# One Trainium2 core, a four-layer image network: every step of the order by hand gets its own time, and the tap spectra become steps of it

## The chip, the core and the metric

The kernel runs on one core of a Trainium2 chip, in one launch. The metric is the device time in microseconds (us). Three runs of the kernel before gave a median of 3265.92 us (3261.18 to 3271.21). A difference of about 0.3% is the least that can be told from no change for this kernel.

The core has five instruction streams that matter here: PE (TensorE, the matmuls), ACT (ScalarE), DVE (VectorE), POOL (GpSimd) and SP (SyncE), which issues nearly all DMA transfers. Each works through its own list strictly in order. Between them there are only semaphores, so an instruction that waits holds up everything behind it on its engine.

## The reference

Eight images of 96 x 56 x 56 go through four layers, each a residual one:

```
x = x + conv_attention(group_norm(x))                      # layer 0
x = x + depthwise3x3(group_norm(x), weights from mean(x))  # layer 1
t = t + fft_block(layer_norm(t)); t = t + ffn(layer_norm(t))      # layer 2
t = t + linear_attention(layer_norm(t)); t = t + ffn(layer_norm(t))  # layer 3
# conv_attention: q, k, v = 1x1 conv of x; a 7x7 convolution over (q*scale, k) gives
#   49 scores for each pixel and head; softmax over the 49; they weigh the 7x7 neighbours of v
# fft_block: linear to 192, relu, FFT over the 3136 tokens, a complex diagonal, relu, inverse FFT, linear
# ffn: 96 -> 384 -> 96, its operands rounded to an 8-bit float
```

## The kernel before, in words

**Layer 0 in spectra.** The 7x7 convolution that makes the scores is done along one image axis in the frequency domain, so its weights are needed as spectra of the 49 taps. These are computed once, in a loop ahead of everything else: for each tap PE makes two matmuls into one of four banks (L784), ACT writes the scaled high half of the result (L1090), DVE the low half (L1378, the remainder of the rounding to 16 bits). A bank is free again after DVE. SP then writes both halves to HBM (`taps_hat`, L546), and a row of biases into the spectra's tile (L550). All engines count up a semaphore `finished`; SP waits for four of them and releases the streams by `begin`. Only then does any engine start on the images.

**One image in three streams.** The *image stream* is layer 0. It has: the group norm `gn0` of the next image; V by matmuls (L806) and the turn of the image (L814, transposes); row transforms (L822); `project` to q and k spectra (L833); `scores` (L852), 30 frequencies in ten chunks of three, 21 matmuls to a frequency. Each chunk needs its piece of the spectra in one of two buffers, filled by `taps_load` (L564). ACT evicts a chunk, SP stores it to HBM (`scores_store`, L574), and three `scores_return` read all of it back in another layout. Then 14 units of two row pairs follow: `row_idft` (L862), softmax on DVE, ACT and POOL, `probs_store` into a band in HBM (L608), `band_load`, `values` (L873) and, for every second unit, `proj` (L882). The *first stream* is layer 1 and half of layer 2: `gn1` (L1420 on DVE, as for gn0), the small network of the depthwise weights (`mlp`, L908), nine taps of the depthwise convolution on DVE (L1544), `xtr`, then seven groups of `tokens` (L917), layer norm, `xt2` (L925), `hidden` (L934), `dft_y` (L942), a trip through HBM (`row_store`, `column_load`), eight groups of dft_x, mix and idft_x (L953, L963), and seven of `turn` (L986) and `idft_y` (L994). The *second stream* is the first FFN, layer 3 and the second FFN (L1004, L1014, L1024, L1185 on ACT, L1258), and last `y_store` (L662), the DMA that writes the image's result.

**What sets the order.** `schedule()` yields one list of steps; each engine keeps those that are its own, in that order. Before, a stream is a row of slots with assumed costs (`COST`, else 0.5 or 1.0). The image stream of image s starts at time s and lasts 1.0, the first stream starts at s + 1 and lasts 1.0, the second at s + 2 and lasts 0.84. So while image s has its layer 0, image s - 1 has its first stream and image s - 2 its second. `taps_load` of chunks 2 to 9 has no slot: `scores_store` of chunk n issues the load of chunk n + 2 behind its own DMA, and so behind its wait for ACT's eviction of chunk n.

## Time and profile before

| | |
|---|---|
| median of three runs | 3265.92 us |
| the profiled execution | 3274.48 us, its span 3272.5 us |
| PE busy | 2360.9 us, 72% of the span |
| DVE, ACT, POOL busy | 1669.4 (51%), 1466.8 (45%), 952.4 us (29%) |
| chain that ended last | PE 38%, DMA 20%, DVE 12%, ACT 10%, POOL 8%, issue 8%, SP's queue 4% |
| idle of PE ahead of the scores (L852) | 145.2 us, most of it for the load of the spectra |

The page is of one execution. Busy shares are a mean over parts that differ: in the first of 40 slices PE is half busy and POOL not at all, in the last six PE has its lowest clock. The steady part, in which three images are in work, repeats eight times less the start and the end, and a change in it counts as often. A line of the chain tells which work or wait ended last at that place; a line of the waits tells what an engine stood still for. "<- issue" is a wait for which the profile shows no releaser.

### The profile page before, as it was taken

The numbers are of one execution on the slowest core, as the hardware profiler recorded it, in microseconds if no ns is written. First come the engines' busy times: TensorE is split into PE (matmuls) and PEld (weight loads), VectorE is DVE, ScalarE is ACT, GpSimd is POOL, SyncE is SP. The second block draws the span as 40 slices with busy tenths as digits, with TensorE's granted clock in tenths as the row PEclk, the third lists the DMA queues.
The fourth block names the chain that finished last, engine by engine and source line by source line (L and its number), as shares of the span: only waits on it lengthen the run. The fifth ranks groups of instructions, "written<-read, shape, count | busy, mean of one in ns | idle before, by whom it ended". The sixth has DMA issues, their size and how long they took to land.

```text
span 3272.5 us, 51624 instructions
## 1 busy us (share of the span) xinstructions
PE 2360.9 (72%) x18248; PEld 1717.7 (52%) x18248; DVE 1669.4 (51%) x4552; ACT 1466.8 (45%) x3110; POOL 952.4 (29%) x1509
## 2 busy tenths in 40 slices
PE   5464577787778776886778777877688777637756
PEld 1053366456655564655655565566465655316624
DVE  7711251457356644646464736473465546463443
ACT  6520113334455444635463535444463545245554
POOL 0000101016331443226221722163223522272142
PEclk9997778798889887988898988989798888757755
DMA  2345636761565266435555266525652555302100
GB/s 101 129 127 134 193 111 140 189 190 53 135 167 174 74 154 155 140 119 134 129 162 158 80 129 184 157 80 136 164 150 90 150 120 157 117 1 67 39 1 15
DMA packets 318362, 401.10 MB, mean 123 GB/s; under 512 B 242254, under 2 KB 283484, under 8 KB 288732
## 3 DMA queue, kind: packets, MB, share of 16 engines
q1 hardware_dynamic: 318108, 397.81, 44.9%
q8 instruction: 148, 2.42, 0.3%
q14 instruction: 106, 0.87, 0.1%
HBM read 322.22 MB, written 75.50 MB: 122 GB/s over the span
## 4 chain that ended last, share of the span: by engine, by line
PE 38%; DMA 20%; DVE 12%; ACT 10%; POOL 8%; issue 8%; SPq 4%; ACTq 0%; DVEq 0%; POOLq 0%
DMA bands<-arena 6%; PE bank L873 6%; DMA arena<-bands 6%; PE bank L852 5%; DMA arena<-taps_hat 4%; ACT arena L1185 4%; PE bank L963 4%; POOL second_ln_scale L739 3%; DVE arena L1378 3%; PE bank L942 2%; DMA arena<-scores_hat 2%; PE bank L953 2%; PE bank L934 2%; SPq L608 2%; POOL second_ln_shift L742 2%
## 5 line engine op out<-in xcount | busy, mean ns | idle before, releaser
L852 PE MATMUL bank<-arena 128*98 128x168 f16 x5040 | 454.0, 251 | 145.2 <-DMA arena<-taps_hat 72.2
L852 PEld LDWEIGHTS bank<-arena 128*98 128x98 f16 x5040 | 429.3, 134 | 167.8 <-issue 85.8
L873 PE MATMUL bank<-arena 128*32 128x224 f32 (+1 forms) x3264 | 360.9, 488 | 151.7 <-DMA arena<-bands 151.7
L873 PEld LDWEIGHTS bank<-arena 128*32 128x32 f32 x3264 | 173.9, 131 | 348.6 <-issue 341.6
L756 POOL CAST arena<-arena 128x512 fp8e5<-128x512 f16 x336 | 231.9, 703 | 317.5 <-DVE arena L1636 316.1
L1266 ACT ACTIVATE arena<-bank 128x512 f16<-128x512 f32 x336 | 194.7, 595 | 212.7 <-PE bank L1014 124.1
L1185 ACT ACTIVATE arena<-arena,second_ln_shift,second_ln_scale 128x96 fp8e5<-128x96 f32 (+1 forms) x672 | 257.6, 458 | 67.7 <-POOL second_ln_shift L743 67.7
L1544 DVE SCALAR_TENSOR_TENSOR arena<-arena,taps 96x3136 f32<-96x3136 f32 x72 | 249.6, 3467 | 0.2
L1014 PE MATMUL bank<-arena,ff_w1q 96*128 96x512 fp8e5 x336 | 141.5, 449 | 128.8 <-ACT arena L1258 102.9
L739 POOL TENSOR_TENSOR second_ln_scale<-second_ln_scale,kept 128x4 f32<-128x4 f32 x168 | 224.6, 1337 | 14.0
L1138 ACT ACTIVATE arena<-bank 96x224 f32<-96x224 f32 x112 | 39.3, 351 | 415.8 <-PE bank L873 415.8
L1636 DVE TENSOR_SCALAR arena<-arena,ff_b1q 128x512 f16<-128x512 f16 x336 | 134.1, 415 | 158.8 <-POOL arena L756 82.5
L714 POOL TENSOR_TENSOR arena<-arena,inv 112x294 f32<-112x294 f32 x112 | 91.1, 814 | 419.2 <-DVE inv L1497 419.1
L738 POOL TENSOR_SCALAR second_ln_scale<-second_ln_mean_var 128x4 f32<-128x4 f32 x168 | 38.6, 230 | 577.9 <-DVE second_ln_mean_var L1569 575.0
L963 PE MATMUL bank<-w2s,arena 96*112 96x96 f32 x928 | 127.0, 297 | 37.9 <-DVE arena L1611 37.0
L963 PEld LDWEIGHTS bank<-w2s,arena 96*112 96x112 f32 x928 | 116.2, 206 | 62.0 <-DVE arena L1611 59.9
L1594 DVE SCALAR_TENSOR_TENSOR arena<-bank,nid,arena 96x224 f32<-96x224 f32 (+1 forms) x128 | 53.8, 421 | 171.8 <-ACT arena L1219 171.2
L738 POOL TENSOR_SCALAR first_ln_scale<-first_ln_mean_var 128x4 f32<-128x4 f32 x56 | 12.7, 226 | 417.4 <-DVE first_ln_mean_var L1569 417.2
L862 PE MATMUL bank<-arena,kept 121*112 121x294 f32 x224 | 94.2, 510 | 49.3 <-DMA arena<-scores_hat 47.8
L1014 PEld LDWEIGHTS bank<-arena,ff_w1q 96*128 96x128 fp8e5 x336 | 32.0, 105 | 184.6 <-ACT arena L1258 117.4
L1566 DVE BATCH_NORM_STATS2 second_ln_stats<-arena 128x6 f32<-128x96 f32 x672 | 121.5, 242 | 1.0
L953 PE MATMUL bank<-arena 112*96 112x112 f32 x928 | 120.5, 291 | 0.0
(197 smaller groups left out, 5014.8 us busy)
## 6 DMA issues: line engine op xcount, KB each, us to landing
arena<-bands SPq DMA_DIRECT2D x112, 1344.0 KB, 6.2
arena<-taps_hat SPq DMA_DIRECT2D x80, 1029.0 KB, 7.0
scratch<-arena SPq DMA_DIRECT2D x224, 96.0 KB, 2.3
arena<-x_in SPq DMA_DIRECT2D x16, 1176.0 KB, 10.2
scores_hat<-arena SPq DMA_DIRECT2D x80, 192.9 KB
arena<-dft_x_in SPq DMA_DIRECT2D x56, 196.0 KB, 3.2
arena<-idft_x_in SPq DMA_DIRECT2D x56, 196.0 KB, 4.9
arena<-scratch SPq DMA_DIRECT2D x8, 1344.0 KB, 8.1
```

Of the source, the lines that this page charges most:

```text
L739: after(eng.tensor_tensor(scale, scale, par("minus_half"), ALU.pow))
L756: eng.tensor_copy(HQ[q % 2][:, m, :], Z16[j % 2], saturate=False).then_inc(up_done, 1)
L852: mm = eng.matmul(bank[0:2 * TAPS, 168 * i:168 * i + 168], WF[n % 2][:, low, i, ky, :], q[g % 2][:, at, :, ky:ky + H], start=(ky == 0 and ...
L873: mm = eng.matmul(bank[32 * h:32 * h + 32, 112 * i:112 * (i + n)], VT[:, PB * u + w - 1, 32 * h:32 * h + 32], BAND[u % 2][:, at:at + (n - ...
L953: mm = eng.matmul(bank[0:96, 112 * i:112 * i + 112], A1[:, at:at + 96], DXS[g % 2][:, i, :], start=True, stop=True)
L963: mm = eng.matmul(bank[0:112, 96 * i:96 * i + 96], XF[g % 2][half][:, i, :], w2s[:, half, :], start=(half == 0), stop=(half == 1 and k + i ...
L1014: eng.matmul(bank[:, :], w1q[FFN[n]][:, 128 * m:128 * m + 128], XQ[q % 2], start=True, stop=True).then_inc(s_full["a"], 1)
L1185: op = eng.activation(norm_tile(n, s, g)[:, t, 0:96], norm_in(n, g)[:, t, :], ACT.Identity, bias=ln_shift[part][:, at % 2, t:t + 1], scale ...
L1266: eng.activation(Y16[j % 2], rear.bank("up", s, i)[:, :], ACT.Identity).then_inc(s_emptied["a"], 1)
L1544: op = eng.scalar_tensor_tensor(out=picture, in0=XD[:, dy:56 + dy, dx:dx + 56], scalar=taps[:, t:t + 1], in1=picture, op0=ALU.mult, op1=AL ...
L1566: op = eng.bn_stats(ln_stats[part][:, at % 2, t, :], norm_in(n, g)[:, t, :])
L1636: eng.tensor_scalar(Z16[j % 2], Y16[j % 2], b1q[FFN[n]][:, m:m + 1], 0.0, ALU.add, ALU.max).then_inc(relu_done, 1)
```

## The change

1. Slots and costs are gone. Each step now has a *phase*, an offset in it and its arguments (`STEPS`); a phase has a start and a period (`PHASES`); images follow at 304.1 (`SAMPLE`). The sum of these numbers sorts all steps. They set only the order: no engine waits for a time.
2. The loop of tap spectra becomes the steps `taps_dft`, `taps_high`, `taps_low`, 49 times for image 0 alone, in phase `hat`, from 5.0 in steps of 0.90, among V, turn and row transforms of image 0 (phase `v`). They use banks 3 to 6, which the image stream does not. `finished` and `begin` are gone; some steps wait for `params_ready` in their place. DVE's remaining parameter work stands ahead of gn0.
3. The spectra are saved in three pieces (chunk 0, chunk 1, the rest), by SP at the first `taps_load`, with the bias row behind them.
4. `taps_load` of chunks 2 to 9 is a step of its own, ahead of the store that issued it before. It waits for PE's `scores` of the chunk that had the buffer, no longer for ACT's eviction of it.
5. Other steps stand in another order, and a few waits make explicit what the old order gave (`v_out` for the last `values` of the image before, `turn_out` for the last `row_idft`, `row_dft_out` for the last `proj`).

```diff
-    parts = [(-1.0, 1.0, 0, -1, list(pipeline(*next_image_slots(0))))]
-    for s in range(samples):
-        parts.append((s, 1.0, 0, s, list(image_slots())))
-        parts.append((s + FIRST_AT, FIRST_SHARE, 1, s, list(first_slots())))
-        parts.append((s + SECOND_AT, SECOND_SHARE, 2, s, list(second_slots())))
...
+SAMPLE = 304.1
+PHASES = dict(
+    v=(11.0, 3.60),
+    project=(47.7, 1.08),
+    scores=(55.8, 3.06),
+    chunk=(63.8, 8.70),
...
+    l1b=(366.7, 0.00),
+    taps9=(369.0, 5.00),
...
+    turn=(617.0, 6.04),
...
+    store=(972.2, 0.00),
+    hat=(5.0, 0.90),
...
+STEPS = dict(
+    v=[("v", -1.01, range(8))],
...
+    scores=[("scores", -0.94, range(30))],
...
+    mlp=[("l1", 22.19, [0]), ("l1b", 4.92, [1])],
...
+    turn=[("turn", -1.99, range(7))],
...
+    y_store=[("store", -1.71, [0])],
+    taps_load=[("v", 0.37, range(2)), ("chunk", -1.79, range(2, 10))],
+    taps_dft=[("hat", 0.00, range(49))],
...
+    for s in range(-1, samples):
+        for step, (phase, at, args) in ((step, place) for step, places_of in STEPS.items() for place in places_of):
+            start, period = PHASES[phase]
+            owner = s + 1 if step in NEXT else s
+            if 0 <= owner < (1 if step in ONCE else samples):
+                order += [(SAMPLE * s + start + period * n + at, len(order) + n, step, owner, i)
+                          for n, i in enumerate(args)]
+    for _, _, step, s, i in sorted(order):
+        yield step, s, i
...
-            eng.wait_ge(finished, 4)
-            for name in begin:
-                eng.sem_inc(begin[name], 1)
+
+            def taps_save():
+
+                eng.wait_ge(tap_low, TAPS)
+                for n0, n1, saved in ((0, 1, taps_saved[0]), (1, 2, taps_saved[1]), (2, CHUNKS, taps_saved[2])):
+                    for low in range(2):
+                        eng.dma_start(taps_hat[n0:n1, :, low].rearrange("n p m -> p n m"),
+                                      WHL[low].rearrange("p (n m) -> p n m", n=CHUNKS)[:, n0:n1]).then_inc(saved, 16)
+                eng.wait_ge(bias_row_ready, 1)
+                eng.wait_ge(bands_zero, 32)
+                eng.dma_start(ST[2 * TURN:2 * TURN + 1], bias_row).then_inc(bias_row_in, 16)
+                eng.wait_ge(bias_row_in, 16)
...
+                if s == 0 and n == 0:
+                    taps_save()
+                if s == 0 and n < 3:
+                    eng.wait_ge(taps_saved[n], 32)
...
-                if n + 2 < CHUNKS:
-                    taps_load(s, n + 2)
...
-            for t in range(TAPS):
+
+            def taps_dft(s, t):
+                if t == 0:
+                    eng.wait_ge(scales_ready, 1)
                 if t >= 4:
                     eng.wait_ge(tap_low, t - 3)
...
+                if s and g == 0:
+                    eng.wait_ge(c_full["d"], image.past("row_idft", s - 1, UNITS - 1))
```

**SP's list where an image's scores begin** (scores_hat<-arena is a store of a chunk, arena<-taps_hat a load of spectra, idft_x_in and dft_x_in are tables of the first stream). Before:

```order
L632 DMA arena<-idft_x_in 112x448 x2
L574 DMA scores_hat<-arena 98x6x84
L564 DMA arena<-taps_hat 128x4116
L574 DMA scores_hat<-arena 98x6x84
L564 DMA arena<-taps_hat 128x4116
L574 DMA scores_hat<-arena 98x6x84
L564 DMA arena<-taps_hat 128x4116
L574 DMA scores_hat<-arena 98x6x84
```

After:

```order
L698 DMA arena<-dft_x_in 112x448 x2
L736 DMA y_out<-arena 96x3136
L706 DMA arena<-idft_x_in 112x448
L638 DMA arena<-taps_hat 128x4116
L706 DMA arena<-idft_x_in 112x448
L650 DMA scores_hat<-arena 98x6x84
L638 DMA arena<-taps_hat 128x4116
L650 DMA scores_hat<-arena 98x6x84
L638 DMA arena<-taps_hat 128x4116
L650 DMA scores_hat<-arena 98x6x84
```

A load now stands ahead of the store that it followed, and `y_store` (y_out<-arena) of an older image stands right ahead of these loads; before, it stood among the last `band_load`s of an image.

**PE's list at the end of an image's scores** (98x168 scores, 64x168 `project`, 128x96 `tokens`, 97x128 `xt2`, 128x192 `hidden`, 128x384 `dft_y`, 97x97 `gram` of layer 3; x21 is one frequency). Before:

```order
L852 MATMUL bank<-arena 98x168 x21
L833 MATMUL bank<-arena,kept 64x168 x2
L917 MATMUL bank<-kept,arena 128x96 x4
L852 MATMUL bank<-arena 98x168 x21
L925 MATMUL bank<-kept,arena 97x128 x4
L852 MATMUL bank<-arena 98x168 x21
L934 MATMUL bank<-w1a,arena 128x192 x4
L852 MATMUL bank<-arena 98x168 x21
L833 MATMUL bank<-arena,kept 64x168 x2
L942 MATMUL bank<-arena,kept 128x384 x2
L1034 MATMUL bank<-arena 97x97 x14
L917 MATMUL bank<-kept,arena 128x96 x4
```

After:

```order
L903 MATMUL bank<-arena,kept 64x168 x2
L922 MATMUL bank<-arena 98x168 x42
L987 MATMUL bank<-kept,arena 128x96 x4
L922 MATMUL bank<-arena 98x168 x63
L987 MATMUL bank<-kept,arena 128x96 x4
L922 MATMUL bank<-arena 98x168 x21
L995 MATMUL bank<-kept,arena 97x128 x4
L922 MATMUL bank<-arena 98x168 x21
L1004 MATMUL bank<-w1a,arena 128x192 x4
L1104 MATMUL bank<-arena 97x97 x14
L1012 MATMUL bank<-arena,kept 128x384 x2
L987 MATMUL bank<-kept,arena 128x96 x4
```

Tokens now start after the 25th of 30 frequencies, before after the 19th, and the first `dft_y` (L942 before, L1012 after) stands behind the last of the scores.

**PE's list at the boundary of two images** (32x224 and 32x112 `values`, 58x96 the `turn` of the first stream, 64x384 `idft_y`, 96x448 `proj`, 128x96 V, 120x96 the turn of the next image). Before:

```order
L873 MATMUL bank<-arena 32x224 x9
L873 MATMUL bank<-arena 32x112 x3
L986 MATMUL bank<-kept,arena 58x96 x8
L882 MATMUL bank<-arena,kept 96x448
L994 MATMUL bank<-arena,kept 64x384 x2
L806 MATMUL bank<-kept,arena 128x96 x4
L814 MATMUL bank<-kept,arena 120x96 x4
L806 MATMUL bank<-kept,arena 128x96 x4
```

After:

```order
L943 MATMUL bank<-arena 32x224 x9
L943 MATMUL bank<-arena 32x112 x6
L1056 MATMUL bank<-kept,arena 58x96 x8
L875 MATMUL bank<-kept,arena 128x96 x4
L1064 MATMUL bank<-arena,kept 64x384 x2
L883 MATMUL bank<-kept,arena 120x96 x4
L1056 MATMUL bank<-kept,arena 58x96 x8
L943 MATMUL bank<-arena 32x224 x9
L943 MATMUL bank<-arena 32x112 x3
L875 MATMUL bank<-kept,arena 128x96 x4
L883 MATMUL bank<-kept,arena 120x96 x4
L952 MATMUL bank<-arena,kept 96x448
```

V of the next image now starts before the last `values`, and the first stream's `turn` and `idft_y`, which stood among the last units, are among V.

## Rows read from the trace of the kernel before

**Rows 1.** Chain that ended last, whole span: start us, length us, what

```profile
1079.79 3.70 DVE gn_stats L1420 x7
...
2838.79 3.70 DVE gn_stats L1420 x7
```

**Rows 2.** Windows: length; busy PE, PEld, DVE, ACT, POOL; clock; DMA; GB/s

```profile
1431.00:1471.00 40.00, 32.17 (x218) 25.86 (x217) 25.78 (x85) 20.35 (x44) 15.48 (x31) 0.83 0.15 51
...
1431.00:1780.00 349.00, 272.01 (x2261) 206.11 (x2261) 192.92 (x559) 169.59 (x382) 121.97 (x189) 0.88 0.51 137
```

**Rows 3.** Timeline of the start, all engines: start, length, engine, line, what, count

```profile
32.76 96.10 ACT L1090 ACTIVATE arena<-bank,tap_scale 128x420 f16<-128x420 f32 x49 [13.87 <-PE bank L784]
...
131.18 1.44 SPq L546 DMA_DIRECT2D taps_hat<-arena  x2
...
141.08 4.17 SPq L550 DMA_DIRECT2D arena<-arena  x1
...
159.45 3.19 POOL L701 MEMSET arena<- 96x3712 f32 x1 [156.40 <-SPq L556]
...
173.53 3.79 DVE L1420 BATCH_NORM_STATS2 gn_stats<-arena 96x6 f32<-96x448 f32 x7 [32.59 <-DMA arena<-x_in]
...
183.89 2.02 PE L806 MATMUL bank<-kept,arena 96*128 96x96 f32 x8 [4.43 <-ACT arena L1144]
...
190.42 0.57 ACT L1107 ACTIVATE arena<-bank 96x480 f32<-96x480 f32 x1 [0.99 <-PE bank L822]
...
207.46 9.50 PE L852 MATMUL bank<-arena 128*98 128x168 f16 x126
```

**Rows 4.** Line L852, the scores matmuls, in one steady sample

```profile
L852 PE MATMUL bank<-arena x630: 233/236/376, 1471.2 to 1578.9; 128*98 128x168 f16 x158
```

**Rows 5.** What PE waited for in that sample: us in total, times, longest

```profile
PE bank L852 <- issue: 8.5, 2, 4.4
...
PE bank L925 <- ACT arena L1185: 8.2, 7, 2.3
...
PE bank L852 <- DMA arena<-taps_hat: 7.9, 2, 4.5
...
PE bank L814 <- DVE arena L1461: 3.9, 1, 3.9
```

**Rows 6.** PE timeline of the same sample

```profile
1484.12 1.71 PE L852 MATMUL bank<-arena 128*98 128x168 f16 x21
...
1503.05 3.15 PE L852 MATMUL bank<-arena 128*98 128x168 f16 x21 [4.38 <-issue]
...
1538.06 0.69 PE L917 MATMUL bank<-kept,arena 96*128 96x96 f32 x4
...
1559.24 1.56 PE L942 MATMUL bank<-arena,kept 128*128 128x384 f32 x4
...
1594.02 1.32 PE L862 MATMUL bank<-arena,kept 121*112 121x294 f32 x2 [4.92 <-DMA arena<-scores_hat]
```

**Rows 7.** SyncE's DMA issues in the same sample

```profile
1496.15 0.46 SPq L564 DMA_DIRECT2D arena<-taps_hat  x1
...
1738.90 0.34 SPq L662 DMA_DIRECT2D y_out<-arena  x1
```

**Rows 8.** VectorE timeline: the first of nine depthwise taps

```profile
1460.87 3.48 DVE L1544 SCALAR_TENSOR_TENSOR arena<-arena,taps 96x3136 f32<-96x3136 f32 x1
```

**Rows 9.** GpSimd timeline: the same power operation, free and beside a tap

```profile
1469.82 1.04 POOL L739 TENSOR_TENSOR second_ln_scale<-second_ln_scale,kept 128x4 f32<-128x4 f32 x1
...
1488.54 4.07 POOL L739 TENSOR_TENSOR second_ln_scale<-second_ln_scale,kept 128x4 f32<-128x4 f32 x1
```

**Rows 10.** Chain at the last units of the sample

```profile
1744.74 7.12 DMA bands<-arena
...
1761.71 5.47 DMA bands<-arena
```

**Rows 11.** One group of the sample's lines: the turn's transposes

```profile
L986 PE MATMUL bank<-kept,arena 96*58 96x96 f32 x56 | 6.6, 265 | 0.0
```

More of the change, by code:

```diff
@@ L109, in k_range @@
     return KG * g, min(KG, K1 - KG * g)
-COST = dict(scores=2.6, tap=3.7, gn1_stats=4.0, gn0_stats=4.0, image=2.5, xtr=3.0, gram=2.5, next_image=2.5)
-UNIT, LAG = 8, 24
-def pipeline(*steps, each=0.5):
-    slots = {}
-    for first, period, name, args in steps:
-        for at, i in enumerate(args):
-            slots.setdefault(first + period * at, []).append((name, i))
-    for at in range(max(slots) + 1):
-        slot = slots.get(at, [])
-        yield max(each, sum(COST.get(name, 0.0) for name, _ in slot)), slot
@@ L195, in second_slots @@
-def second_slots():
-    norms = [(2, g) for g in range(7)]
-    yield from pipeline(
-        *ffn_steps(0, 0, 32), (36, 12, "stats", norms), (37, 12, "moments", norms),
-        (45, 12, "apply", norms), (119, 1, "gram", range(2)), (123, 4, "chain_out", range(5)),
-        (125, 4, "chain", range(1, 5)))
-    yield from pipeline(
-        (0, 12, "xt3", range(7)), (1, 12, "xt3_out", range(7)), (4, 12, "attend", range(7)),
-        (5, 12, "attend_out", range(7)), *ffn_steps(1, 7, 31), (90, 4, "out", range(7)), (91, 4, "out_out", range(7)),
-        (117, 1, "y_store", [0]))
+SAMPLE = 304.1
@@ L275, in back @@
     return divmod(at, per) if at >= 0 else None
-NORM_ORDER = {"first": [(0, g) for g in range(7)], "second": []}
-for _, slot in second_slots():
-    NORM_ORDER["second"] += [i for step, i in slot if step == "stats"]
-NORM_AT = {i: (part, at) for part, order in NORM_ORDER.items() for at, i in enumerate(order)}
-for step in ("moments", "apply"):
-    assert NORM_ORDER["second"] == [i for _, slot in second_slots() for name, i in slot if name == step]
-def norm_at(s, i):
-    part, at = NORM_AT[i]
-    return part, len(NORM_ORDER[part]) * s + at
 class Ring:
@@ L329, in hybrid_kernel, with norm_at @@
         steps_of_all = list(schedule(samples))
+        norm_order = {"first": [], "second": []}
+        for step, s, i in steps_of_all:
+            if step == "stats":
+                norm_order["first" if i[0] == 0 else "second"].append((s, i))
+        norm_places = {i: (part, at) for part, order in norm_order.items() for at, i in enumerate(order)}
+        def norm_at(s, i):
+            return norm_places[s, i]
         image = Ring(banks[0:3], image_jobs(steps_of_all))
@@ L481, in hybrid_kernel @@
         tap_low = semaphore("tap_low")
[L482 removed]
+        taps_saved = [semaphore(f"taps_saved{i}") for i in range(3)]
         zeroed = semaphore("zeroed")
@@ L1455, in values_in @@
                 b_v = par("b_v").rearrange("p (k c) -> p k c", k=3)
+                if s and g == 0:
+                    eng.wait_ge(c_full["a"], image.past("values", s - 1, UNITS - 1))
                 eng.wait_ge(c_full["d"], image.past("v", s, g))
```

287 lines of the change are left out of this document (181 added, 106 removed).

## The prediction

> **What bounds the kernel now.** I read the chain of waits first. Its gn_stats rows, one for each image, lie 351.8 us apart in the steady part: (2838.79 - 1079.79) / 5 [rows 1]. After the last of them 433.7 us follow to the end of the span of 3272.5. So a saving in the steady part counts some seven times, one in the preparation once. Next, the windows: in 349 us of a steady sample PE is busy 272.0 us, DVE 192.9, POOL 122.0, at a mean clock of 0.88 [rows 2]. PE is the nearest to full and still idles 77 us. The waits of PE say where: ahead of the scores matmuls 8.5 us without a named releaser and 7.9 for the load of spectra, 8.2 ahead of xt2 (L925) for ACT, 3.9 at L814 [rows 5]. The timeline of the start shows the other large piece: 207.46 us pass before the first scores matmul [rows 3], where in a steady sample 40 us of V's stage come ahead of it [rows 2, 4].
>
> **The preparation: -12 us.** Before, ACT works off 49 taps from 32.76 for 96.10 us, 1.96 each; SP saves at 131.18; DVE's remaining parameters end at 141.08, where the bias row is issued; the barrier opens at 159.45; gn0 starts at 173.53, V at 183.89, scores at 207.46 [rows 3]. After, parameters cost DVE 141.08 - 131.18 = 9.9, so they are ready at 42.7, and gn0 to V takes 183.89 - 173.53 = 10.4: V can start at 53. The taps share ACT and DVE with image 0's V, turn and row transforms. They are the longer chain: 96.1 us, plus 14 of ACT's evictions at 0.57 [rows 3], makes 8, plus 2 for DVE's last: 53 + 106 = 159. The save and the bias row took 159.45 - 131.18 = 28.3; I keep that, since the store of all ten chunks still precedes the bias row, and SP waits for it: 187. The first load takes 6.9 (issued 1496.15, its matmuls at 1503.05 [rows 6, 7]): 194 against 207.46, -13, of which I take 12. The first tap stands right behind gn0's matmuls in PE's list, so the start of 53 is firm. If the bias row passes the save instead of queueing behind it, the load waits for one chunk of ten, and some 23 more are saved: lower bound -36. Upper bound 0, if each eviction between the taps costs ACT a full round trip over PE.
>
> **Loads of spectra: -8 a period.** The 30 frequencies last from 1471.2 to 1578.9 [rows 4], 3.59 us each. 16.4 us of that are waits for spectra (8.5 + 7.9 [rows 5]). Behind a wait the 21 matmuls take 3.15 us, otherwise 1.71 [rows 6]; with four such waits the clock could cost 4 x 1.44 = 5.8 more. A load now waits for PE alone, not for ACT's eviction and the store. So the scores could gain 0 to 22 us.
>
> PE's wait between bursts at the lower clock is what the Trainium skill describes in "TensorE: Matmul & The Clock Gate", section "HAM oscillation — how this bites in real kernels": a matmul loop that stands for its DMA is throttled again each time. The 3.15 against 1.71 agrees; by that rule the saving would be the whole 22.
>
> I take 8, for another chain arrives. In the new table the second `mlp` stands at 366.7 + 4.92 - 304.1 = 67.5, just behind the fifth frequency (67.1), where before it stood ahead of `project`. The first depthwise tap thus moves from 1460.87 [rows 8] to about 1471.2 + 5 x 3.6 = 1489, 28 us later. Tokens came 77 us after it, at 1538.06 [rows 6]; with the taps closer together I estimate about 1550 (1567 with nothing gained). The last frequency now stands behind the first xt2. The first dft_y came 21.2 us after the first tokens (1559.24), xt2 earlier than that [rows 6]: scores end by about 1571, not 1579, so -8.
>
> **xt2: -3 a period.** Its 8.2 us for ACT's norms are in seven waits [rows 5]. Moved to behind the scores they stand among other work, and I expect a third of it to go. Bounds 0 and -8.2.
>
> **`y_store`: -2.** At 1738.90 [rows 7] this transfer of 1.2 MB stood ahead of the band loads, and the chain has one of 7.12 us there and one of 5.47 later [rows 10]: 1.65 for one load, 3.3 if two are hit. Ahead of the spectra it can delay their load by as much, which lies in the bound of the term above.
>
> **V and turn: +1.** V's stage is PE's: 32.2 busy of 40 us [rows 2]. `turn` (6.6 us of matmuls [rows 11]) and `idft_y`, taken as much again, leave the units, where PE waits for bands anyway, for this stage: +13. They fill its idle 7.8, and with that the wait of 3.9 at L814 [rows 5]; the clock of 0.83 in this stage [rows 2] has room for the rest. Bounds +9 and -4.
>
> **Costs taken as nothing.** The explicit waits repeat what the queues' order gave; behind `v_out` stands DVE's whole list, but the last `values` that it waits for stands close to it in PE's list. The parameter waits hold once. `first_read` moves to later loads, with the whole scores stage as its cover; if that goes, it costs a load, 7 us.
>
> **The sum.** A period: -8 - 3 - 2 + 1 = -12, and six steady ones: -72. Image 0's scores, where ACT and SP have nothing else to do: -5 (five loads by about 1). The first period with two streams: -6. The tail, where image 7's `turn` meets the second stream earlier: -5. With the preparation -100. Against the profiled execution's 3274.5 that is 3174.5; the median of the runs is 8.6 below that execution, so 3166.
>
> **Rivals.**
> B, all waits go. Scores, xt2, y_out and L814 give their bounds: 22.2 + 8.2 + 3.3 + 3.9 = 37.6 a period, 226 in six, and the preparation 36: about 3274.5 - 226 - 36 - 8 (start and end as above, halved) - 8.6 = 2996. For it: idle of PE is 77 us, so all of this is there. Against it: the later taps.
>
> C, the depthwise chain paces the sample. Tokens come at 1567, dft_y at 1588; the scores gain nothing, and neither does xt2. The preparation, image 0 and y_out are left: -12 - 5 - 6 x 1 = -23, so 3243. Close to it a case in which the preparation gains nothing either, evictions and taps waiting for each other in turn: 3257 to 3275.
>
> D, slower. In SP's list the first `row_store` (434.1 + 19.84 - 304.1 = 149.84 in the table) stands ahead of the last `scores_return` (150.69). It waits for dft_y's eviction. If tokens come at 1567 and dft_y at 1588, the return is issued at 1590, and the first row_idft, which came 1594.02 - 1578.9 = 15.1 after the scores [rows 4, 6] and waited 4.92 of it for this return, comes at about 1605: +11 a sample. Six of these, less 29 (12 + 5 + 2 x 6): 3274.5 + 66 - 29 - 8.6 = 3303. It decides from about 1578 for dft_y; each 1 us beyond is 1 us a sample.
>
> What would bring D about is on POOL: a norm operation takes 1.04 us alone and 4.07 beside a tap [rows 9]. The taps and the norms of the second stream, which share the scores stage as before, are now also close to the norms of the tokens.
>
> The Trainium skill has this in "SBUF — State Buffer", section "Who interferes with whom": DVE's second pair of ports is GpSimd's, and one locks the other out. The rows agree. It speaks for D, and by it nine taps would cost the norms up to 9 x 3 us.
>
> **How the numbers follow.** Main case 0.50 (3120 to 3215), B 0.22, C 0.10, no gain at all 0.06, D 0.12. 0.3% is 9.8 us, about what a measurement here can tell from no change. Faster by more: main, B and nearly all of C, 0.81. Within: 0.07. Slower: 0.12. The range from 3015 to 3260 leaves out the lowest part of B and all of D.
>
> **What would show it.** First scores matmul at about 194. gn_stats rows about 340 apart. Waits of the scores for spectra near nothing, and in their place a wait of xt2 or tokens on DVE's taps at the end of the scores. `row_store` issued before the last store of the scores, or else D. The prediction is wrong if the distance of gn_stats rows has not shrunk, or if the last frequency is followed by dft_y without any wait: then B.

## The result and the profile after

The changed kernel takes 3003.24 us (median of four runs, 2999.72 to 3020.09). Runs of the kernel before beside it gave 3268.57. The ratio is 0.9196 with a 95% interval of 0.9151 to 0.9241: 265 us or 8.0% faster. I had forecast 100 us and 3166, with a range from 3015 to 3260. The time lies just below the range, next to rival B's 2996. The profiled execution after took 3020.09 us, the longest of the four; its span is 3018.2.

The page's busy times of the changed kernel (busy us, share of the span, instructions):

```profile
PE 2281.2 (76%) x18248; PEld 1664.4 (55%) x18248; DVE 1663.9 (55%) x4552; ACT 1457.0 (48%) x3110; POOL 950.8 (32%) x1509
```

PE does the same 18248 matmuls in 80 us less: its clock was higher (mean 0.866, before 0.835). The other 175 us of the span are idle time that is gone.

**Where the gain lies.** PE's timeline of the changed kernel gives the first matmul of V of images 2 and 7:

```profile
689.79 1.06 PE L875 MATMUL bank<-kept,arena 96*128 96x96 f32 x8
...
2313.13 1.06 PE L875 MATMUL bank<-kept,arena 96*128 96x96 f32 x8
```

A period is (2313.13 - 689.79) / 5 = 324.7 us, against 351.8 [rows 1], or 350.8 when the kernel before is measured from first V to first V too. For one steady sample I cut the time at five points: first V, first scores, end of scores, first and last row_idft, first V of the next image. The windows of the kernel before (length; busy us and instructions of PE, PEld, DVE, ACT, POOL; granted clock; DMA share; GB/s), the last row being the whole sample:

```profile
1430.40:1471.20 40.80, 32.80 (x224) 26.50 (x223) 26.52 (x86) 20.35 (x44) 16.22 (x31) 0.83 0.16 57
1471.20:1579.20 108.00, 81.85 (x867) 71.70 (x867) 58.67 (x151) 51.64 (x111) 58.42 (x80) 0.91 0.51 129
1579.20:1594.00 14.80, 7.50 (x36) 5.98 (x34) 3.35 (x14) 4.55 (x10) 4.82 (x5) 0.74 0.37 68
1594.00:1747.20 153.20, 125.94 (x953) 89.47 (x953) 95.45 (x292) 88.89 (x207) 40.01 (x71) 0.89 0.61 164
1747.20:1779.10 31.90, 23.62 (x183) 12.13 (x183) 8.62 (x17) 4.16 (x10) 2.19 (x2) 0.84 0.57 167
1430.40:1779.10 348.70, 271.71 (x2259) 205.79 (x2257) 192.62 (x558) 169.59 (x382) 121.67 (x189) 0.88 0.51 137
```

And of the changed kernel:

```profile
1337.80:1381.90 44.10, 40.16 (x306) 26.99 (x304) 26.17 (x80) 23.35 (x51) 10.33 (x28) 0.96 0.30 114
1381.90:1480.20 98.30, 70.54 (x789) 63.41 (x790) 63.94 (x149) 44.53 (x94) 61.78 (x76) 0.88 0.50 133
1480.20:1498.50 18.30, 11.35 (x88) 9.30 (x87) 3.52 (x13) 6.83 (x18) 5.02 (x6) 0.96 0.52 91
1498.50:1644.30 145.80, 124.61 (x968) 89.64 (x971) 96.97 (x311) 88.86 (x213) 43.12 (x79) 0.92 0.66 175
1644.30:1658.30 14.00, 12.76 (x112) 6.85 (x113) 2.52 (x5) 4.65 (x10) 0.79 (x1) 1.00 0.64 177
1337.80:1658.30 320.50, 259.43 (x2259) 196.18 (x2257) 193.11 (x557) 168.21 (x383) 121.03 (x188) 0.92 0.55 149
```

By stage the sample changed by +3.3 (V, with 82 more matmuls), -9.7 (scores), +3.5 (return), -7.4 (units) and -17.9 (from the last row_idft to the next V): -28.2 in all. Of it 12.3 are PE's busy time at a higher clock and 15.9 idle time. One sample is not quite the mean: over images 2 to 6, the five steady samples, the changes are +1.7, -9.5, +3.0, -3.8 and -17.6, in all -26.2. So the largest piece is the short last stage, for which I had a sum near zero. The five samples together, before and after:

```profile
729.48:2483.61 1754.13, 1362.03 (x11282) 1028.22 (x11280) 965.62 (x2786) 848.20 (x1910) 610.75 (x941) 0.87 0.51 136
```

```profile
689.79:2313.13 1623.34, 1319.09 (x11282) 998.48 (x11281) 963.11 (x2785) 842.48 (x1911) 605.42 (x940) 0.90 0.54 146
```

PE is busy 8.6 us less a sample and idle 17.6 us less.

A part of the last stage has only moved across the cut: in the changed kernel the last 24 matmuls of `values` and 2 of `proj` come behind the first V, and are counted in V's stage. In the run a3 below, V starts behind them. There the two stages of one sample are:

```profile
1659.09:1695.90 36.81, 33.84 (x270) 23.29 (x268) 24.93 (x78) 22.71 (x50) 10.44 (x28) 1.00 0.30 107
1959.20:1981.17 21.97, 17.91 (x150) 9.31 (x149) 3.63 (x7) 5.49 (x10) 0.79 (x1) 1.00 0.57 179
```

So with like cuts both stages are shorter than before, V's too, though it holds 46 matmuls more. In the mean of five samples V's stage and the last one together take 74.8 us before and 58.9 in the changed kernel.

The waits of PE in that sample (us in total, times, longest), the answer to [rows 5]:

```profile
PE bank L1074 <- ACT arena L1257: 11.8, 6, 4.0
PE bank L922 <- issue: 9.8, 1, 9.8
PE bank L1012 <- DVE arena L1647: 9.5, 1, 9.5
PE bank L932 <- DMA arena<-scores_hat: 6.3, 1, 6.3
PE bank L1084 <- ACT arena L1330: 4.8, 3, 3.2
```

xt2's wait and the one ahead of the image's turn are gone. The scores (L922) still wait 9.8 us, now once, ahead of the last three frequencies, which use the last load, and dft_y (L1012) has a new wait of 9.5. So it was not rival B, which took all these waits away.

The largest line of the waits of the kernel before stands in none of the rows that I had read: `values` waiting for their bands. Over the five steady samples, before and after:

```profile
PE bank L873 <- DMA arena<-bands: 66.6, 29, 6.2
```

```profile
PE bank L943 <- DMA arena<-bands: 13.0, 11, 2.4
```

That is 13.3 and 2.6 us a sample, the largest piece of the idle time that is gone.

**The start gained nothing.** ACT's timeline with the taps (compare [rows 3]):

```profile
52.46 19.81 ACT L1161 ACTIVATE arena<-bank,tap_scale 128x420 f16<-128x420 f32 x10
...
93.88 4.17 ACT L1161 ACTIVATE arena<-bank,tap_scale 128x420 f16<-128x420 f32 x2 [1.54 <-PE bank L857]
97.54 0.91 ACT L1179 ACTIVATE arena<-bank 96x480 f32<-96x480 f32 x1
...
102.00 0.83 ACT L1171 ACTIVATE arena<-bank 120x384 f32<-120x384 f32 x1
104.37 4.17 ACT L1161 ACTIVATE arena<-bank,tap_scale 128x420 f16<-128x420 f32 x2 [1.54 <-PE bank L857]
```

And the timeline of all engines where the save, the bias row and the first loads are issued:

```profile
174.43 5.71 SPq L621 DMA_DIRECT2D taps_hat<-arena  x6
...
180.27 3.17 SPq L625 DMA_DIRECT2D arena<-arena  x1
202.54 12.99 SPq L638 DMA_DIRECT2D arena<-taps_hat  x3
207.55 12.27 PE L922 MATMUL bank<-arena 128*98 128x168 f16 x126 [30.63 <-DMA arena<-taps_hat]
```

First scores at 207.55, before at 207.46. The taps began at 52.46, as worked out, but took until 174, not 159: 10.5 us go by from 93.88 to 104.37 for four taps, two evictions, and waits of ACT for PE.

**The tail.** From the last row_idft of image 7 to the end of the span, before, and then after:

```profile
2803.10:3272.50 469.40, 280.56 (x1606) 197.91 (x1606) 217.70 (x727) 223.31 (x496) 170.75 (x298) 0.62 0.12 34
```

```profile
2612.50:3018.20 405.70, 265.41 (x1638) 185.65 (x1638) 215.24 (x729) 225.99 (x503) 175.06 (x298) 0.66 0.14 39
```

It is 64 us shorter: 15 of busy time and 49 of idle time. Two waits in it, before and then after, are those of the two matmul steps at the head of an FFN group (the turn of the normed tokens, L1004 and L1074, and the first product, L1014 and L1084), which wait for ACT:

```profile
PE bank L1004 <- ACT arena L1185: 56.2, 22, 7.3
PE bank L1014 <- ACT arena L1258: 38.6, 24, 4.8
```

```profile
PE bank L1074 <- ACT arena L1257: 39.1, 20, 7.4
PE bank L1084 <- ACT arena L1330: 15.4, 12, 4.5
```

They fall by 40 us together, and a wait for POOL ahead of the second product (L1024, L1094) rises by 17.

### The profile page after: what moved, and what is told of

Read it like the earlier page. It is cut to its first block, busy times and chain, and to the rows that moved or that the text cites. A ratio compares the mean times of both kernels' runs of the same rounds, so it can differ in the third digit from the quotient of the medians.

```text
span 3018.2 us, 51620 instructions
## 1 busy us (share of the span) xinstructions
PE 2281.2 (76%) x18248; PEld 1664.4 (55%) x18248; DVE 1663.9 (55%) x4552; ACT 1457.0 (48%) x3110; POOL 950.8 (32%) x1509
## 4 chain that ended last, share of the span: by engine, by line
PE 42%; DMA 15%; DVE 15%; issue 11%; POOL 8%; ACT 6%; SPq 3%; POOLq 0%; DVEq 0%; ACTq 0%
PE bank L922 8%; PE bank L943 6%; DMA bands<-arena 5%; DVE arena L1615 5%; PE bank L1033 3%; PE bank L1023 3%; DMA arena<-x_in 3%; POOL second_ln_scale L809 2%; DMA arena<-scores_hat 2%; POOL arena L826 2%; DVE gn_stats L1489 2%; PE bank L903 2%; PE bank L1012 2%; ACT arena L1257 2%; PE bank L875 2%
## 5 line engine op out<-in xcount | busy, mean ns | idle before, releaser
L922 PE MATMUL bank<-arena 128*98 128x168 f16 x5040 | 455.5, 253 | 119.8 <-issue 74.4
L922 PEld LDWEIGHTS bank<-arena 128*98 128x98 f16 x5040 | 431.8, 136 | 149.4 <-issue 143.2
L826 POOL CAST arena<-arena 128x512 fp8e5<-128x512 f16 x336 | 280.5, 848 | 425.6 <-DVE arena L1707 422.3
L809 POOL TENSOR_TENSOR second_ln_scale<-second_ln_scale,kept 128x4 f32<-128x4 f32 x168 | 204.8, 1219 | 14.0
L808 POOL TENSOR_SCALAR second_ln_scale<-second_ln_mean_var 128x4 f32<-128x4 f32 x168 | 82.0, 488 | 377.6 <-DVE second_ln_mean_var L1640 372.6
L1210 ACT ACTIVATE arena<-bank 96x224 f32<-96x224 f32 x112 | 39.3, 351 | 305.1 <-PE bank L943 305.1
L1084 PE MATMUL bank<-arena,ff_w1q 96*128 96x512 fp8e5 x336 | 141.1, 448 | 50.5 <-ACT arena L1330 43.0
L1012 PE MATMUL bank<-arena,kept 128*128 128x384 f32 x224 | 101.2, 575 | 56.7 <-DVE arena L1647 56.7
L1074 PE MATMUL bank<-ident_f,arena 128*96 128x128 fp8e5 x448 | 53.0, 251 | 105.3 <-ACT arena L1257 105.0
L1544 DVE TENSOR_TENSOR arena<-bank,arena 128x504 f16<-128x504 f32 (+1 forms) x96 | 57.1, 596 | 136.7 <-ACT arena L1192 136.5
L1033 PE MATMUL bank<-w2s,arena 96*112 96x96 f32 x928 | 114.7, 279 | 15.9 <-DVE arena L1682 15.7
L1094 PE MATMUL bank<-ff_w2q,arena 128*128 128x96 fp8e5 x1344 | 89.6, 226 | 44.8 <-POOL arena L826 34.6
```

Source lines behind the costliest of these rows:

```text
L809: after(eng.tensor_tensor(scale, scale, par("minus_half"), ALU.pow))
L826: eng.tensor_copy(HQ[q % 2][:, m, :], Z16[j % 2], saturate=False).then_inc(up_done, 1)
L922: mm = eng.matmul(bank[0:2 * TAPS, 168 * i:168 * i + 168], WF[n % 2][:, low, i, ky, :], q[g % 2][:, at, :, ky:ky + H], start=(ky == 0 and ...
L1012: eng.matmul(bank[:, 0:384], par("dft_y"), HH[g % 2][:, xh], start=True, stop=True).then_inc(f_full["ad"[xh]], 1)
L1033: mm = eng.matmul(bank[0:112, 96 * i:96 * i + 96], XF[g % 2][half][:, i, :], w2s[:, half, :], start=(half == 0), stop=(half == 1 and k + i ...
L1084: eng.matmul(bank[:, :], w1q[FFN[n]][:, 128 * m:128 * m + 128], XQ[q % 2], start=True, stop=True).then_inc(s_full["a"], 1)
```

## The experiments

All ratios are to the kernel before, run on the same chip; the changed kernel has 0.9196, and 0.9214 (0.9171 to 0.9257) when repeated beside the last group. 0.01 is 33 us, so that a cost read against 0.9214 is 6 us below the same against 0.9196. A kernel is called by the first two characters of its name (a1, b1, and so on); the theories are numbered in the expectations.

**Parts undone in the changed kernel.**

a1, y_store back:

```diff
-    y_store=[("store", -1.71, [0])],
+    y_store=[("store", -61.10, [0])],
```

> The changed kernel, with y_store alone put back in front of the last band load of an image (in the last place where its data is ready). Theory 1 (the gain of 28 us a sample is at the boundary of two images, because V and turn now stand between the last units): the store in that place holds one band load for 2 to 7 us, but V of the next image covers it: 3003 to 3020. Theory 2 (the transfer's collision with the bands was the main loss before): 3060 to 3130.

Measured 3024.57 us, 0.9293 (0.9249 to 0.9337), 5 us above theory 1's range. The two intervals of the changed kernel end at 0.9241 and 0.9257, so between nothing and some 40 us. Over the five steady samples PE's waits for bands rise from 13.0 to 24.9 us, 2.4 us each. Theory 2's 60 to 130 is out.

a2, loads coupled to the stores again:

```diff
-    taps_load=[("v", 0.37, range(2)), ("chunk", -1.79, range(2, 10))],
+    taps_load=[("v", 0.37, range(2))],
...
                               SF[n % 2].rearrange("m f e q -> m (f e) q")).then_inc(scores_out[n % 2], 16)
+                if n + 2 < CHUNKS:
+                    taps_load(s, n + 2)
```

> The changed kernel, with the loads of spectra 2 to 9 issued again by the store of the chunk two before, behind ACT's eviction and that store. The scores took 108.0 us a sample before and 98.3 after. Theory 2 (the separate loads made this gain of 9.7): 8 x 8 to 10 us slower, 3065 to 3080. Theory 1 (the scores gained from other work having left their stage): under 2 us a sample, 3003 to 3020.

Measured 3059.18 us, 0.9370 (0.9323 to 0.9417): +51 to +57 us, 7 an image. The scores of images 0 and 1 take 10 and 8 us longer, those of the steady samples 6. Theory 2 is right in the changed order, 6 us below its range.

a3, V later:

```diff
-    v=(11.0, 3.60),
+    v=(14.5, 3.60),
```

> The changed kernel, with the whole V phase 3.5 later in the table, so that V of the next image starts behind the last values instead of ahead of them. Theory 1 (V fills the round trips of the last bands): PE waits again for the last bands, 5 to 15 us at each of seven boundaries, 3040 to 3110. Theory 3 (no place in particular; PE had its work in another order everywhere and its clock rose): 3003 to 3015.

Measured 2998.80 us, 0.9204 (0.9169 to 0.9239), no difference. V's start ahead of the last values is worth nothing, and that half of theory 1 falls.

a4, turn back ahead of V:

```diff
-    turn=(617.0, 6.04),
+    turn=(596.0, 2.90),
```

> The changed kernel, with turn and idft_y of the first stream back among the last units, ahead of V (phase from 596.0 in steps of 2.9 instead of 617.0 and 6.04). My prediction took their 13 us of matmuls in V's stage as a loss of 1 us a sample: by it this kernel is about 7 us faster, 2996. Theory 1 (they are what keeps PE at work among V's evictions and their waits for DVE are hidden there): 5 to 13 us a boundary slower, 3040 to 3090.

Measured 3045.81 us, 0.9341 (0.9305 to 0.9376): 42 to 47 us slower (against 0.9214 and 0.9196), and not 7 us faster. Its windows for V, for the scores and for the last row_idft to V:

```profile
1345.20:1390.80 45.60, 39.92 (x229) 25.60 (x228) 20.12 (x67) 20.99 (x44) 10.49 (x28) 0.72 0.24 87
1390.80:1488.30 97.50, 75.59 (x789) 67.27 (x790) 62.24 (x149) 44.47 (x94) 61.97 (x76) 0.82 0.50 134
...
1652.70:1677.40 24.70, 23.25 (x190) 12.62 (x189) 9.59 (x18) 7.50 (x16) 0.77 (x1) 1.00 0.49 151
```

Two things are to be seen. The last stage takes 24.7 us, not 14.0, and PE works 23.3 of them: turn stands on the path there. And V's stage, without the 77 matmuls that turn and idft_y have there, takes 45.6 us, not less than 44.1: its clock is 0.72 instead of 0.96. This sample is the slowest of a4's five steady ones, though. They have 39.3 to 45.6 us (mean 42.1) at 0.72 to 0.91, the changed kernel 42.8 to 44.4 (mean 43.5; 42.6 when repeated) at 0.96 to 1.00. The fastest one, with as many matmuls as the slowest:

```profile
1677.37:1716.66 39.29, 31.74 (x229) 20.61 (x228) 20.18 (x67) 20.85 (x44) 10.44 (x28) 0.91 0.28 100
```

So the 77 matmuls cost V's stage some 1 us or nothing, because the clock is higher with them. All five steady samples of a4:

```profile
688.69:2341.87 1653.18, 1351.66 (x11283) 1010.37 (x11281) 962.95 (x2785) 842.43 (x1910) 603.08 (x940) 0.88 0.53 144
```

PE idles 301.5 us in them, in the changed kernel 304.3. So the 30 us that a4 takes longer are busy time: as many matmuls at 0.88 of the clock instead of 0.90.

**Is it the clock?**

c1, a4 with work doubled:

```diff
-                for i in range(4):
+                for i in (0, 1, 2, 3, 0, 1, 2, 3):
...
-                for i in range(4):
+                for i in (0, 1, 2, 3, 0, 1, 2, 3):
```

(in turn_x and row_dft, with turn moved as in the kernel ahead of this)

> The changed kernel with turn and idft_y ahead of V (3046 us without more), and each group of the image's turn and of its row transforms issued twice into the same bank: some 10 us more of matmuls in V's stage of each image, of no use. Theory 4 (turn among V is worth its place because PE kept at work there keeps the granted clock up): the added work is paid for by the clock, V's stage at 0.9 or more where a4 has 0.72, and the time is 3020 to 3050. Rival (turn's place matters for what waits for it, not for the clock): 8 x 8 to 10 us more, 3110 to 3130.

Measured 3061.90 us, 0.9343 (0.9305 to 0.9381), the ratio of a4. Its V stage:

```profile
1360.80:1402.00 41.20, 36.57 (x313) 27.91 (x312) 19.95 (x67) 20.62 (x44) 10.40 (x28) 1.00 0.27 97
```

With 84 matmuls more this sample's stage is 4.4 us shorter than that of a4's slowest sample, at 1.00 instead of 0.72. In the mean it is as long: 41.2 us at 1.00 in four of the five steady samples, 46.7 at 0.84 in the other, 42.3 in the mean where a4 has 42.1. So the clock pays for useless work there, and for turn too. The total stays at a4's, some 12 us above theory 4's range and 48 below the rival's, since the last stage is as long as in a4. Theory 4 holds for what turn's place is worth, not for the gain as a whole: V's stage and the last together have 74.8 us before, 67.2 in a4 and 58.9 in the changed kernel, so that half of their gain is there with turn in its old place.

**The depthwise chain.**

a5, the chain earlier:

```diff
-    l1=(342.7, 4.11),
-    l1b=(366.7, 0.00),
-    taps9=(369.0, 5.00),
+    l1=(336.5, 4.11),
+    l1b=(341.0, 0.00),
+    taps9=(347.0, 5.00),
...
-    token=(434.1, 9.62),
+    token=(412.0, 9.62),
...
-    k=(530.0, 6.89),
+    k=(510.0, 6.89),
```

(xtr, column and k2 as well by 19 to 22, the steps of l1 closer together; turn as in a4, since the image of the first stream can't be built while turn reads its buffer)

> The changed kernel with turn and idft_y ahead of V (3046 us), and the depthwise chain of the first stream 20 to 22 earlier in the table (second mlp ahead of project, tokens from the 18th frequency, the stage of dft_x and idft_x 20 earlier), about where the kernel before had it. Theory 7 (the later chain helps: dft_x, mix and idft_x then lie beside the last units and cover their band loads): slower, 3070 to 3120, with 5 us or more a sample of waits for bands again. My forecast's view (the later chain costs; that is why I cut the gain of the scores to 8): faster, 3000 to 3040.

Measured 3089.23 us, 0.9421 (0.9381 to 0.9461): 26 us slower than a4, whose interval ends just below at 0.9376. The sign is theory 7's, its mechanism is not: PE's waits for bands are 0.2 us in five samples. In the mean of these the scores go from 96.7 (a4) to 89.3 us, the units from 148.6 to 150.0 and V's stage from 42.1 to 51.6. So the chain where the kernel before had it does shorten the scores, and V's stage pays for it. Why it does is not tested; in one sample `project` waits 3.8 us for DVE, which has a depthwise tap there now.

**Parts alone in the kernel before.**

b1, loads split:

```diff
-        (0, 1, "scores", range(NF)), (3, 3, "scores_out", range(CHUNKS)), (4, 3, "scores_store", range(CHUNKS)),
+        (0, 1, "scores", range(NF)), (3, 3, "scores_out", range(CHUNKS)), (4, 3, "scores_store", range(CHUNKS)), (3, 3, "taps_load", range(2, CHUNKS)),
...
-                if n + 2 < CHUNKS:
-                    taps_load(s, n + 2)
```

> The kernel before, with one part of the change alone: the loads of spectra 2 to 9 as steps of their own, ahead of the store that issued them. Undoing this part in the changed kernel cost some 57 us (3059 against 3003). Theory 2 (the loads by themselves): 40 to 60 us faster than before, 3200 to 3220 where before has 3260. Rival (it pays only where tokens and dft_y no longer stand among the last scores, as in the changed order): 0 to 20 us faster, 3240 to 3260.

Measured 3241.68 us, 0.9934 (0.9906 to 0.9961): 21 us, the rival's case. Its scores of image 0 and of image 4:

```profile
207.70:273.70 66.00, 54.70 (x656) 49.71 (x654) 4.37 (x8) 9.52 (x16) 0.00 (x0) 0.92 0.71 178
1460.70:1568.60 107.90, 83.44 (x867) 73.53 (x867) 58.83 (x151) 51.34 (x111) 58.73 (x81) 0.86 0.50 129
```

Image 0's scores gain 10 us (207.5 to 283.9 before) and image 1's 7. In the steady part they stay at 107. There one wait for spectra is left:

```profile
PE bank L850 <- DMA arena<-taps_hat: 9.7, 1, 9.7
```

SP issues that load 2.0 us behind the first of the `scores_return`; i5 below tests such neighbours in the changed kernel. And the first product of the FFN (L1012) waits for ACT 16.4 us a sample instead of 11.3. The place of tokens and xt2, which the rival names, can't be the whole reason: in a5 they stand among the scores again and the scores take 89.3 us with separate loads, 101.6 when the loads are coupled too (a6).

b3, the first stream longer, and so its turn later:

```diff
-FIRST_AT, FIRST_SHARE = 1.0, 1.0
-SECOND_AT, SECOND_SHARE = 2.0, 0.84
+FIRST_AT, FIRST_SHARE = 1.0, 1.06
+SECOND_AT, SECOND_SHARE = 2.06, 0.84
```

> The kernel before, with its first stream lasting 1.06 instead of 1.0 of an image and the second starting at 2.06, so that the last three of seven groups of turn and idft_y stand among V of the next image. Theory 4 (turn among V holds the granted clock up where V and the first scores run: the changed kernel has 0.96 and 0.88 there, with turn put back 0.72 and 0.82, the kernel before 0.83 and 0.91): clock of V's stage over 0.9, 3 to 7 us a sample, 3210 to 3245 against 3260. Theory 3 (no place by itself does anything; only all together): 3250 to 3270.

Measured 3262.90 us, 1.0012 (0.9996 to 1.0029): nothing, theory 3's case. The clock of V's stage in the five steady samples is 0.79 to 0.88 (0.76 to 0.83 before), not over 0.9. The edit stretches the whole first stream, so it moved much besides turn, and tells little against theory 4. It shows one thing more: PE waits only 16.7 us for bands in the five samples, where it waited 66.6, and no time is won. PE's busy time is 46 us longer, at 0.86 of the clock instead of 0.87.

**The tail.** h1, the changed order up to the last values of image 7, then the steps left in the order of the kernel before:

```diff
+    order = list(schedule_of_after(samples))
+    cut = order.index(("values", samples - 1, UNITS - 1)) + 1
+    left = set(order[cut:])
+    yield from order[:cut]
+    yield from (entry for entry in schedule_of_before(samples) if entry in left)
```

> The changed kernel up to the last values of the last image, and from there on all steps left in the order of the kernel before. From there to the end the kernel before took 436 us, the changed one 384. Theory 5 (the order in the tail itself is better): 3003 + 35 to 55, 3038 to 3058. Rival (the streams simply stood further on at the cut): 3000 to 3015.

Measured 3054.68 us, 0.9369 (0.9344 to 0.9394): theory 5, +51 to +57 us. Its tail from the last row_idft:

```profile
2583.50:3054.70 471.20, 282.73 (x1638) 197.78 (x1637) 219.82 (x729) 227.26 (x503) 170.83 (x298) 0.63 0.12 34
```

471 us as before, against 405.7, and the two waits of the FFN for ACT are back at 57.7 and 38.8 us. In the runs below, a7 with the tail of before has 463 us, and a6 with the changed one 413. So the order of the tail makes its length, whatever came ahead of it.

**All together.** a6 is a2, a5 (with a4) and a1 in one; a7 adds the tail. No edit is new.

> The changed kernel with four parts undone together: turn and idft_y ahead of V, the depthwise chain 20 to 22 earlier (both as in a5, ratio 0.942 to the kernel before), the loads of spectra issued by the stores again, and y_store ahead of the last band load. Theory 9 (these parts carry the steady gain and add up): 0.942 + 0.017 + 0.008 = 0.967 of the kernel before. Rival (with the chain early the loads cost more, as the scores and the tokens then wait for each other as before): 0.975 or more. Third case (they overlap: what one loses the other hides): 0.942 to 0.955.

Measured 3154.64 us, 0.9679 (0.9645 to 0.9712).

> The same with the tail of the kernel before as well (from the last values of the last image on, worth 0.017 alone). Theory 9: 0.984, so that 0.016 of the gain of 0.080 is left for the places not touched (units, V, norms). If under 0.96, more than half of the gain is in places no run has touched.

Measured 3201.92 us, 0.9833 (0.9791 to 0.9875). Both hit theory 9's numbers: the parts add up, and they are 0.064 of 0.080 (0.062 of 0.079 against the changed kernel on the same chip), four fifths of the gain. PE's waits for bands stay at 1.6 and 1.8 us a sample in these two, where the kernel before has 13.3.

**Attempts at a faster version.**

i1, first_read later:

```diff
-    first_read=[("l1", 93.25, [0])],
+    first_read=[("l1", 115.30, [0])],
```

> The changed kernel, with first_read (1.2 MB of the next image's residual, which stood right behind the last load of spectra) moved behind the last return of the scores. In the changed kernel the last chunk of scores waits 8 to 10 us for its load, which shares the DMA engines with this transfer. Theory 6 (the collision makes that wait): 5 to 8 us a sample, 2940 to 2965 against 3003. Rival (the depthwise chain, by which tokens and dft_y come when they come, takes it all back): 2993 to 3005.

Measured 3002.88 us, 0.9215 (0.9191 to 0.9239). The last chunk still waits 7.5 to 9.3 us: this transfer was not its cause.

i5, the first return later:

```diff
-    scores_return=[("back0", -9.79, [0]),
+    scores_return=[("back0", -7.50, [0]),
```

> The changed kernel with the first scores_return (15 of 30 frequencies, small packets) issued behind the last load of spectra instead of ahead of it. With first_read moved away, the last chunk of scores still waited 7.5 to 9.3 us. Theory 6b (this return holds up the last load): the wait falls below 3 us, and the kernel gains 3 to 7 us a sample, 2950 to 2980. Rival (the wait goes and tokens or the later return take it back): 2993 to 3005.

Measured 3020.23 us, 0.9211 (0.9165 to 0.9258). Here a part of the cause is met: the wait falls from 9.8 to 5.6 us, not below 3, and the scores from 98.3 to 93.8. But the first row_idft waits longer for the returns, so that nothing is won (the waits of one sample):

```profile
PE bank L932 <- DMA arena<-scores_hat: 14.6, 1, 14.6
...
PE bank L922 <- issue: 5.6, 1, 5.6
```

i2, bias row first:

```diff
+                eng.wait_ge(bias_row_ready, 1)
+                eng.wait_ge(bands_zero, 32)
+                eng.dma_start(ST[2 * TURN:2 * TURN + 1], bias_row).then_inc(bias_row_in, 16)
+                eng.wait_ge(bias_row_in, 16)
                 eng.wait_ge(tap_low, TAPS)
```

(and the same four lines removed behind the save)

> The changed kernel with the row of biases sent ahead of the saved spectra instead of behind them. In the changed kernel the save is issued at 174.4 and the first load only at 202.5, behind the bias row that waits for the whole save. Theory 8 (this order is all that keeps image 0's scores from starting): scores at 185 to 188 instead of 207.6, and 15 to 22 us off the end, 2981 to 2988. Rival (the spectra of the first chunk land late in any order, since all pieces share the queues): scores at 200 or later, 2995 to 3005.

Measured 2996.73 us, 0.9147 (0.9105 to 0.9189); its interval overlaps the changed kernel's. The loads are now issued at 179.93, yet the first scores came at 205.44: the rival's case. What they wait for is the save itself, 10.3 MB issued ahead of them.

i6, two pieces saved first:

```diff
+                    taps_save(((0, 1, taps_saved[0]), (1, 2, taps_saved[1])))
...
+                if s == 0 and n == 1:
+                    taps_save(((2, CHUNKS, taps_saved[2]),))
```

(with i2's, i1's and a3's edits)

> The changed kernel with V behind the last values, first_read later, the bias row ahead of the saved spectra, and of those only the pieces of chunks 0 and 1 saved ahead of the first two loads, the other eight behind them. Theory 8b (8.2 MB of the save stand in the queues ahead of the first load): scores of image 0 at 185 to 190 instead of 205 to 207, chunk 2 waits for its load until about 215, in all 10 to 20 us ahead, ratio 0.912 to 0.916. Rival (image 0's lead is lost again behind later waits): 0.918 to 0.922.

Measured 3005.84 us, 0.9224 (0.9194 to 0.9254). Its scores of image 0:

```profile
184.17 10.98 PE L924 MATMUL bank<-arena 128*98 128x168 f16 x126 [8.01 <-DMA arena<-taps_hat]
215.28 7.71 PE L924 MATMUL bank<-arena 128*98 128x168 f16 x84 [20.12 <-DMA arena<-taps_hat]
```

They start at 184, so theory 8b has the cause. But chunk 2 then waits 20 us, the scores end at 271.0 against 274.7, and the rival has the time, 0.9224 where it had said 0.922 at most. No version beat the changed kernel by more than the intervals. The last group also held c0, the changed kernel itself:

> The changed kernel as it is, for comparison on the same chip: 0.9196 of the kernel before, 2995 to 3010 us.

Measured 3007.05 us, 0.9214 (0.9171 to 0.9257).

## Why the prediction was wrong

**V and turn, +1 a period: the step that failed most.** I wrote that turn and idft_y leave the units "where PE waits for bands anyway", and so charged their 13 us to V's stage and credited the units with nothing. It is the other way round. In the changed order they are on the path in the last stage: in the mean 25.1 us with them (a4), nearly all of it PE's, and 15.4 without. In V's stage they are all but free, 43.5 us with them and 42.1 without, since the stage without them has a clock of 0.72 to 0.91 (a4, c1). 42 to 47 us of the gain are here. I had taken the chain's rows of band transfers [rows 10] for what set the end. They did end last there, but the same stretch of the trace has PE busy for 23.6 of 31.9 us, and without the waits for bands this work is what is left.

In a4's slowest sample the granted clock fell to 0.5 (1.2 GHz) in V's stage, where PE stood five times, 4.7 us in all, between short pieces for DVE and ACT. The Trainium skill, "TensorE: Matmul & The Clock Gate", section "HAM oscillation — how this bites in real kernels", describes such a fall for a loop that stands for DMA; 0.72 to 0.91 in a4, and 1.00 in four of five samples with 84 matmuls more, agree with it. For the scores, where I had weighed it, its whole 22 us did not come.

**The waits for bands: in no term.** The four waits from which the sum was made leave out the two largest lines of the kernel before: 13.3 us a sample for bands and 11.3 ahead of the FFN's first product (L1014) for ACT. Of the bands I had priced only what `y_store` does to them, 2. They fall to 2.6, and stay away with four parts undone (a6, a7), so their end comes with places of the order that no run touched. What that is worth in time is not shown: in b3 they ended too, and PE's busy time took it back.

**The tail, -5: mis-sized.** It is 64 us by the trace and 51 to 57 by h1. I read one profile of a steady sample and gave the tail a guess, though it is a seventh of the span at the lowest clock (0.62) and every step there stands in the new order too. 40 of them are the FFN's two waits for ACT, which h1 brings back; which steps' places end them is not settled.

**Loads and scores, -8: right in size, for another reason.** The scores gained 9.7. I had cut the bound of 22 for the depthwise chain. The chain was indeed later (first tap 14.0 us after the first scores, tokens 63.7 after that, where they had been 77.2), and the first dft_y came behind all scores. But tokens wait for no tap at the end of the scores, as I had said they would. What is left is the wait ahead of the last load, 9.1 us a sample (before 15.9 for spectra in all); i5 puts a part of it down to the first return. With the chain early (a5) this wait is 0.7 and the scores are 7.4 us shorter. So, as far as a5 shows, the later chain does cost the scores time, by that load and not by tokens, and it saves more in V's stage, which I had not seen. Undone, the separate loads cost 51 to 57 us in this order, and alone they gave 21 in the old one, 17 of them in the scores of images 0 and 1 (a2, b1). One thing in the table of before misleads: of the 145.2 us ahead of the scores the page names the load for 72.2, half and not most.

**xt2, -3: too small.** Its 8.2 are gone; a wait of 9.5 ahead of dft_y and more ahead of the second stream's L1074 (11.8, before 3.3 at L1004) took that back.

**`y_store`, -2:** 2.4 us of waits for bands in a1's samples; its time alone stays unclear between 0 and 40 us.

**The preparation, -12: nothing.** Start of the taps (52.46 for 53), save and bias row (28.1 for 28.3) and load (5.0 for 6.9) were right. What failed is "96.1 us, plus 14 of ACT's evictions at 0.57" and 2 for DVE's last: from 52.46 to 174.4 it took 122 us, not 106. The evictions took 0.83 to 0.93 each, 12 us instead of 8, ACT waited 9.9 us for PE, 1.5 at four turns of the round, and DVE's last tap ended 8 us behind ACT's. The waits are the upper bound that I had named.

**Rival D** did not come: dft_y came 3.6 us after the last scores and not 9, so that the first row_idft came 18.3 us after them where it had been 14.8. **The range** missed because it left out part of B, whose price was that of the bounds of the four waits; the gain came to that size from other places (the last stage, which I had at nothing, the bands, which I had at 2, the tail, which I had at 5). That the time lies 7 us from B's is chance.

What stays open: a fifth of the gain (0.017) is in steps that no run touched. In a6's sample the units and the last stage together still take less than before, 172.5 against 185.1 us. The waits for bands that are gone in it fit that, but no run in the changed order tests them alone. Nor is it tested why V's stage is longer with the chain early.

## What to carry to other kernels

Before saying that moved work was hidden where it stood, look at that very stretch by itself: if the engine is busy for most of it, the work is on the path as soon as the wait beside it goes, whatever the chain names. Read several samples of a stage: the same matmuls took 39.3 to 45.6 us in one run. List the waits from the largest down before pricing any. Undo one part of an order at a time in the new kernel, not in the old one: here the parts added up to 0.064 in the new order, while alone in the old one they gave 0.007 and nothing. And a steady period is not the whole: cut the start and the tail out and read them as stages of their own.

## What was not expected of the hardware

84 matmuls of no use cost V's stage no time, 42.3 us in the mean of five samples instead of 42.1, as the granted clock was 1.00 in four of them instead of 0.72 to 0.91. A load of 1.0 MB that was issued 5.7 us behind 10.3 MB of stores on the same issuing engine landed 25 us later (179.93 to 205.44), where it took 5 us with the stores done. With 2.1 MB of stores ahead of it and the other 8.2 behind it (i6) it took 5.9 (178.23 to 184.17). The Trainium skill, "DMA: Bandwidth & Descriptors", section "Queues, rings and completion order", says that on each DMA engine the descriptors of one issuing engine's queue are consumed in ring order; i2 and i6 agree.
